# A Fourier tower: forward transforms by chunk pairs on 128 partitions, two sets of spectra, a quarter of the relu on GpSimd, and a read-out in token layout

**Profile.** How to read it: one execution, slowest core, us unless ns; L and a number is a source line. 1 busy time by engine, 2 the same in 40 slices (tenths; PEclk the granted TensorE clock), 3 DMA queues, 4 the chain that set the end, 5 groups by cost and what they waited for, 6 DMA issues and landing times.

```text
span 1804.0 us, 55653 instructions
## 1 busy us (share of the span) xinstructions
PE 1482.3 (82%) x23398; PEld 1096.1 (61%) x23398; DVE 1094.3 (61%) x1716; ACT 962.9 (53%) x1460; POOL 115.2 (6%) x143
## 2 busy tenths in 40 slices
PE   6889995788799884788899856887999862686998
PEld 6778882556578762556787732666777610665444
DVE  1358887464388785563588765543788831753555
ACT  1334334684477655872676637854777511322565
POOL 0010100110000000100101001100000003000000
PEclk9889997698699995897899976985999976685999
DMA  3026689996289999992599999972799966100551
GB/s 134 3 75 237 212 309 264 251 257 212 96 299 365 318 329 277 260 283 87 202 344 342 353 283 267 272 245 97 262 342 350 370 219 186 44 1 30 166 169 35
DMA packets 170157, 398.95 MB, mean 221 GB/s; under 512 B 22768, under 2 KB 25328, under 8 KB 156848
## 3 DMA queue, kind: packets, MB, share of 16 engines
q1 hardware_dynamic: 162224, 344.99, 57.9%
q0 software_dynamic: 7680, 50.34, 11.1%
HBM read 267.23 MB, written 128.06 MB: 219 GB/s over the span
## 4 chain that ended last, share of the span: by engine, by line
PE 57%; DMA 21%; DVE 6%; issue 6%; ACT 5%; SPq 4%; DVEq 0%; ACTq 0%
PE bank L746 10%; PE bank L760 10%; PE bank L709 7%; DMA area_o<-u_scratch 6%; PE bank L722 5%; DMA area_v<-u_scratch 5%; DMA u_scratch<-area_v 5%; PE bank L737 4%; DMA u_scratch<-area_x 4%; PE bank L770 3%; PE bank L918 3%; PE bank L941 3%; SPq L436 2%; PE bank L765 2%; PE bank L698 2%
## 5 line engine op out<-in xcount | busy, mean ns | idle before, releaser
L746 PEld LDWEIGHTS bank<-gi,area_pt 96*64 96x64 f32 x4096 | 225.8, 138 | 56.2 <-issue 48.7
L746 PE MATMUL bank<-gi,area_pt 96*64 96x128 f32 x4096 | 240.6, 276 | 8.6 <-ACT area_pt L999 7.8
L1161 DVE COPY area_x<-bank 128x288 f32<-128x288 f32 (+1 forms) x128 | 73.2, 572 | 203.9 <-PE bank L709 142.6
L1031 ACT ACTIVATE area_o<-area_o,scf 128x512 f32<-128x512 f32 x192 | 139.0, 805 | 56.4 <-DMA area_o<-u_scratch 39.6
L1179 DVE BATCH_NORM_STATS2 stats<-area_v 128x6 f32<-128x512 f32 x256 | 159.1, 677 | 7.5 <-ACT area_v L1005 7.5
L1179 DVE BATCH_NORM_STATS2 stats<-area_x 128x6 f32<-128x512 f32 x256 | 158.8, 677 | 4.2 <-ACT area_x L1005 4.2
L1031 ACT ACTIVATE area_v<-area_v,scf 128x512 f32<-128x512 f32 x192 | 139.7, 806 | 23.8 <-DMA area_v<-u_scratch 23.8
L1161 DVE COPY area_pt<-bank 96x384 f32<-96x384 f32 (+1 forms) x192 | 107.6, 594 | 71.1 <-PE bank L746 55.1
L1005 ACT ACTIVATE area_v<-bank,wb_now 128x512 f32<-128x512 f32 x128 | 80.9, 683 | 113.9 <-PE bank L770 65.4
L760 PEld LDWEIGHTS bank<-fyi,area_x 64*128 64x128 f32 x2048 | 120.7, 189 | 31.4 <-issue 20.4
L760 PE MATMUL bank<-fyi,area_pt 64*128 64x128 f32 x2048 | 131.5, 278 | 5.1 <-DVE area_pt L1161 5.1
(11 more groups left out here) (191 smaller groups left out, 2309.0 us busy)
## 6 DMA issues: line engine op xcount, KB each, us to landing
u_scratch<-area_v SPq DMA_DIRECT2D x60, 1024.0 KB, 8.9
u_scratch<-area_x SPq DMA_DIRECT2D x60, 1024.0 KB, 9.9
area_v<-u_scratch SPq DMA_DIRECT2D x53, 1024.0 KB, 8.8
area_x<-u_scratch SPq DMA_DIRECT2D x53, 1024.0 KB, 8.1
area_o<-u_scratch POOLq DMA_DIRECT2D x48, 512.0 KB, 16.4
area_o<-u_scratch SPq DMA_DIRECT2D x48, 512.0 KB, 22.2
area_v<-u_scratch POOLq DMA_DIRECT2D x48, 512.0 KB, 18.9
area_v<-u_scratch SPq DMA_DIRECT2D x48, 512.0 KB, 21.5
```

The costliest lines, as they stand in the source:

```text
L746: mm = pe.matmul(ps[cols, k * P:(k + 1) * P], src[:, 4 * n + k, cols], gi[0:96, h * P:(h + 1) * P], start=True, stop=True)
L1031: done = act.activation(at, at, ACT.Relu, bias=scf[:, 16 + o:17 + o], scale=scf[:, o:o + 1])
L1161: return dve.tensor_copy(dst, src)
```

**Starting point.**

| what | us |
|---|---|
| median of 3 runs | 1800.4 (1799.3 to 1807.34) |
| the profiled execution, its own time | 1805.84 |
| the profiled execution, its span | 1804.0 |
| PE busy (matmul) | 1482.3, 82% of the span |
| DVE busy | 1094.3, 61% |
| ACT busy | 962.9, 53% |
| POOL busy | 115.2, 6% |

**Computes.**

```python
for i in range(4):
    x_ft = rfft2(v)                                  # v: 64 x 32 x 64 x 64
    out_ft[:, :, :12, :12]  = einsum('bixy,ioxy->boxy', x_ft[:, :, :12, :12], W1[i])
    out_ft[:, :, -12:, :12] = einsum('bixy,ioxy->boxy', x_ft[:, :, -12:, :12], W2[i])
    v = irfft2(out_ft) + einsum('bcxy,cd->bdxy', v, w_w[i]) + w_b[i]
    v = batch_norm(v, bn_g[i], bn_b[i])              # statistics over images and pixels
    if i < 3: v = relu(v)
h = squeeze(einsum('bcxy,cu->bxyu', v, q_w) + q_b)   # 32 channels -> 1
h = h + attention(layernorm(h))
h = h + experts(layernorm(h))
```

**Change tried.** The forward stage takes chunks by pairs. One transfer loads a quarter for both chunks of a pair on 128 partitions: buffer 0 holds the first half of the pixels' rows of both chunks, buffer 1 the second half. The x job contracts each half of the partitions for its own chunk, so a pair has its spectra only after both buffers; there are now two sets of spectra, used by turns, and the order is x(2), y(0), x(3), y(1). GpSimd takes the fourth 512-column block of each quarter for batch norm and relu, as max(x * scale, -bias), which leaves the bias out; a constant is added afterwards to the zero frequency before the mix. All loads are issued on the SyncE queue, and the load of the mix weights is issued after the y job of the last but one pair. The read-out multiplies by a 128 x 64 matrix per block, accumulating in PSUM, so that the result comes out in token layout; h_scratch with its stores and loads is gone.

```diff
-FWD_PAIR = y_jobs(0) + x_jobs(2) + y_jobs(1) + x_jobs(3)
+FWD_PAIR = x_jobs(2) + y_jobs(0) + x_jobs(3) + y_jobs(1)
...
-        spec = [area_p, area_o[:, COLS:COLS + 4096]]
+        spec = [[area_t, area_s[:, 0:4096]], [area_p, area_o[:, COLS:COLS + 4096]]]
...
-            def load_forward(c, p, q):
-                src = block_of(c).rearrange("n (x o) w -> (n x) (o w)", x=XQ)
-                at = oh * COLS + q * QUART
-                eng.dma_start(v_fwd[p][oh * S:(oh + 1) * S, q * QUART:(q + 1) * QUART], src[:, at:at + QUART])\
-                   .then_inc(f_in[oh][p][q], 16)
...
+                def load_forward(c, q):
+                    pair, at = c // 2, c % 2 * COLS + q * QUART
+                    src = u_dram[2 * pair:2 * pair + 2].rearrange("c n (x o) w -> (c n x) (o w)", x=XQ)
+                    sp.dma_start(v_fwd[c % 2][:, q * QUART:(q + 1) * QUART], src[:, at:at + QUART]).then_inc(f_in[c % 2][q], 16)
...
+                stored_up_to(0, 0)
+                stored_up_to(1, 0)
+                stop_for(sp, "sp", stage_cp, m * STAGED + STAGED)
+                for q in range(4):
+                    load_forward(0, q)
...
+                stored_up_to(0, PAIRS - 1)
+                stop_for(sp, "sp", stat_done, m * (16 * CHUNKS) + 16 * (CHUNKS - 1))
+                for q in range(4):
+                    if q:
                         store(INV_LAST, before, PAIRS - 1, 1, q)
+                    load_forward(1, q)
...
+                pe_done(fwd_pair(m, PAIRS - 2), FWD_PAIR, place(FWD_PAIR, "yd", 1, 1, 1))
+                weights(m)
...
-                for o in range(4 * q, 4 * q + 4):
+                for o in range(4 * q, 4 * q + 3):
                     at = v_fwd[c % 2][:, o * 512:(o + 1) * 512]
-                    done = act.activation(at, at, ACT.Relu, bias=scf[:, 16 + o:17 + o], scale=scf[:, o:o + 1])
+                    o += c % 2 * 16
+                    done = act.activation(at, at, ACT.Relu, bias=scf[:, C + o:C + o + 1], scale=scf[:, o:o + 1])
...
-                forward_loads(pool, "pool", m, 1, (lambda: None,) * 3)
+                for c in range(CHUNKS):
+                    for q in range(4):
+                        stop_for(pool, "pool", f_in[c % 2][q], m * (16 * PAIRS) + (c // 2 * 16 + 16))
+                        o = 4 * q + 3
+                        at = v_fwd[c % 2][:, o * 512:(o + 1) * 512]
+                        o += c % 2 * 16
+                        pool.tensor_scalar(at, at, scf[:, o:o + 1], scf[:, 2 * C + o:2 * C + o + 1], ALU.mult, ALU.max)\
+                            .then_inc(v_pool, 1)
...
-                for g in range(4):
-                    n = 4 * c + g
...
-                    for j in range(4):
-                        mm = pe.matmul(bank[n % BANKS][32 * j:32 * j + 32, :], a32[:, :],
-                                       v_last[READ_BUF[c]][g][:, j * 512:(j + 1) * 512], start=True, stop=True)
+            for k in range(CHUNKS):
+                for q in range(4):
+                    if k >= 2:
+                        pe.wait_ge(fin_in[k - 2][q], 16)
+                    v = v_last[k][q].rearrange("p (n b e y) -> p n b e y", n=4, b=BQ, e=B2)
+                    for n in range(4):
+                        for e in range(B2):
+                            at = (4 * q + n) * S
+                            mm = pe.matmul(bank[k][e * S:(e + 1) * S, 0:BQ * S], a_read[:, at:at + S], v[:, n, :, e],
+                                           start=(q == 0 and n == 0), stop=(q == 3 and n == 3))
                     mm.then_inc(read_mm, 1)
```

More of the change, by code:

```diff
@@ L45 @@
 V_ACT = 2 * 4 * CHUNKS
-BN_STEPS = 16
+BN_STEPS = 18
 BN_EPS = 1e-5
@@ L67, in x_jobs @@
 def x_jobs(c):
-    return [("xd", c, r, oh) for r in range(4) for oh in range(2)]
+    return [("xd", c, r, k) for r in range(4) for k in range(2)]
 def y_jobs(c):
@@ L95 @@
 INV_LAST = inverse_jobs(0) + inverse_jobs(1, last=True)
-SEGS = (FIELD, FWD_FIRST, FWD_PAIR, FWD_LAST, MIX, INV_FIRST, INV_PAIR, INV_LAST)
-AFTER_X = (FWD_PAIR, FWD_LAST)
+SEGS = (FIELD, FWD_FIRST, FWD_SECOND, FWD_PAIR, FWD_LAST, MIX, INV_FIRST, INV_PAIR, INV_LAST)
+AFTER_X = (FWD_SECOND,)
+AFTER_XY = (FWD_PAIR, FWD_LAST)
 GROUP = {"xd": 2, "yd": 4, "mix": 4, "out": 4}
@@ L153, in bank_free @@
         return 1, j - 3
+    if any(seg is s for s in AFTER_XY) and j < 4:
+        return 1, j - 1
     return j % 2, j // 2 + 1
@@ L228, in build @@
         pick_c = sb("pick_c", P)
-        row_c = sb("row_c", 16)
-        sc_diag = sb("sc_diag", 32)
-        scf = sb("scf", 32)
+        row_c = sb("row_c", C + 1)
+        sc_diag = sb("sc_diag", 3 * C)
+        scf = sb("scf", 3 * C)
+        offset = sb("offset", 1)
         xs = area_x
@@ L256, in build @@
         v_last.append([area_s[:, 512:512 + QUART], area_s[:, 512 + QUART:512 + 2 * QUART],
[L257 to L260, removed]
+                       area_x[:, COLS:COLS + QUART], area_x[:, COLS + QUART:COLS + 2 * QUART]])
+        v_last.append(v_last[0][0:3] + [area_t[:, 0:QUART]])
+        v_last.append(v_last[0][3:4] + v_last[1][0:3])
+        v_last.append(v_last[1][3:4] + v_last[2][0:3])
+        READ_BY_ACT = (0, 2, 4, 6, 7)
+        READ_BY_DVE = (1, 3, 5)
+        a_read = pw
         h = area_t[:, 2048:4096]
@@ L299, in build @@
         wc_in = sem("wc_in")
-        f_in = [[[sem(f"f_in{h}{p}{q}") for q in range(4)] for p in range(2)] for h in range(2)]
+        f_in = [[sem(f"f_in{p}{q}") for q in range(4)] for p in range(2)]
+        v_pool = sem("v_pool")
+        dc_added = sem("dc_added")
         g_in = sem("g_in")
@@ L322, in build @@
         tail_in = sem("tail_in")
-        fin_in = [sem(f"fin_in{k}") for k in range(2, CHUNKS)]
+        fin_in = [[sem(f"fin_in{k}{q}") for q in range(4)] for k in range(2, CHUNKS)]
+        a_in = sem("a_in")
         read_mm = sem("read_mm")
@@ L529, in _ @@
                     store(INV_LAST, before, PAIRS - 1, 0, q)
[L531 to L536, removed]
-                        store(INV_LAST, before, PAIRS - 1, 1, q)
-                def third():
-                    for dst, src in ((wconv[:, :], w_bd[bass.ds(m + 1, 1)]), (gi[0:96, :], c_gi[bass.ds(m + 1, 1)])):
-                        sp.dma_start(dst, src.rearrange("a p n -> (a p) n")).then_inc(wc_in, 16)
@@ L543, in _, with stored_up_to @@
-                forward_loads(sp, "sp", m, 0, (first, second, third))
-                weights(m)
+                def load_forward(c, q):
+                    pair, at = c // 2, c % 2 * COLS + q * QUART
+                    src = u_dram[2 * pair:2 * pair + 2].rearrange("c n (x o) w -> (c n x) (o w)", x=XQ)
+                    sp.dma_start(v_fwd[c % 2][:, q * QUART:(q + 1) * QUART], src[:, at:at + QUART]).then_inc(f_in[c % 2][q], 16)
+                def stored_up_to(c, i):
+                    for q in range(4):
+                        stop_for(sp, "sp", v_out[c][q], m * (16 * PAIRS) + (16 * i + 16))
@@ new lines, in _ @@
+                stored_up_to(0, 0)
[3 more added lines that the diff above has]
+                    load_forward(0, q)
+                sp.dma_start(gx[:, :], c_g[bass.ds(m, 1)].rearrange("a p n -> (a p) n")).then_inc(g_in, 16)
+                store(INV_LAST, before, PAIRS - 1, 1, 0)
+                stored_up_to(0, PAIRS - 1)
+                stop_for(sp, "sp", stat_done, m * (16 * CHUNKS) + 16 * (CHUNKS - 1))
@@ new lines, in _ @@
+                for q in range(4):
+                    if q:
+                        store(INV_LAST, before, PAIRS - 1, 1, q)
+                    load_forward(1, q)
+                for dst, src in ((wconv[:, :], w_bd[bass.ds(m + 1, 1)]), (gi[0:96, :], c_gi[bass.ds(m + 1, 1)])):
+                    sp.dma_start(dst, src.rearrange("a p n -> (a p) n")).then_inc(wc_in, 16)
+                stored_up_to(1, PAIRS - 1)
+                for c in range(2, CHUNKS):
+                    for q in range(4):
+                        if c < 4:
+                            pe_done(at_fwd(m), FWD_FIRST, place(FWD_FIRST, "xd", c - 2, q, 1))
+                        else:
+                            pe_done(fwd_pair(m, c // 2 - 2), FWD_PAIR, place(FWD_PAIR, "xd", 2 + c % 2, q, 1))
+                        load_forward(c, q)
@@ L547, in _, with load_last @@
                     load(v_inv[0], 0, 0, q)
+                pe_done(fwd_pair(m, PAIRS - 2), FWD_PAIR, place(FWD_PAIR, "yd", 1, 1, 1))
+                weights(m)
                 inverse(m)
-            def load_last(k, quarters=range(4)):
+            def load_last(k, *quarters):
                 for q in quarters:
-                    if k == 3 and q == 2:
-                        sp.wait_ge(pe_job, pe_last + group_no(INV_LAST, place(INV_LAST, "out", 0, 3, 3)) + 1)
-                    sp.dma_start(quarter(v_last[READ_BUF[k]][q], 0), stored(READ_ORDER[k], q)).then_inc(fin_in[k - 2], 16)
+                    sp.dma_start(quarter(v_last[k][q], 0), stored(READ_ORDER[k], q)).then_inc(fin_in[k - 2][q], 16)
             pe_last = N_ALL.pe - size(INV_LAST).pe
```

(156 more changed lines are left out.)

60 lines of the change are left out of this document (11 added, 49 removed).

**Predicted.** DMA was taken to pace the forward stages before, and PE after, at about 107 us. From 1800 us, 57 us in forward stages and 38 us in the read-out were subtracted, giving 1705 us, between 1660 and 1752.

**Effect.** Faster: a run takes 6.4% less time than it did.

The kernel after takes 1687.48 us (median of 4 runs, 1683.85 to 1691.47) against 1803.87 us for the kernel before in the same job: a ratio of 0.9363, 95% interval 0.9326 to 0.94, faster. Medians here are of all executions and ratios only of those in the faster of the chip's two states, so the two can differ a little. The profiled execution spans 1682.1 us, 121.9 us less than the one of before.

What follows compares the result with a forecast made beforehand.

Steps and rivals of the forecast that it cites:

- 57 us in the forward stages: Three forward stages, taken as 140, 134 and about 134 us, each fall to 117 us, giving up some 57 us.
- 38 us in the read-out: Read-out, 1454.6 to 1531.4 us before: small stores and reloads of h go, the first norm starts earlier; gain 38 us.
- Loads set the pace, and whole 128-partition transfers lift it: Forward stages: DMA paces at 271 GB/s with 64-partition halves; loads across all partitions go at 350 GB/s, 104 us.
- The rate forecast, 350 GB/s: Forward loads were expected to reach the 350 GB/s of whole 128-partition blocks in the last inverse stage.
- The second set of spectra lets the next x transform run early: Forward stages: the next x transform can run before the pair's y transforms; no size given.
- PE becomes the limit, at 117 us a stage: Forward stages: PE's unchanged work, about 107 us, limits, plus about 10 us at the start while stores fill the queues.
- GpSimd keeps up at under 1 us an operation: Forward stages: GpSimd's 32 operations each cost under 1 us, at the pace of its copies (1728 columns in 1.63 us).
- The relief of ScalarE: Forward stages: ACT drops a quarter of 128 relus at 0.805 us, some 26 us, to about 72 us.
- about 5 us a chunk, 40 us in all: Read-out matmuls: twice the streaming work per chunk, two column groups side by side, priced from 56 matmuls in 8.75 us.
- The overlap: Read-out: the first row norm can begin after six chunks, overlapping the remaining matmuls; part of the 38 us gain.

**Why the prediction was right in its direction and range, and where its terms were off.**

The forecast was 1705 us, between 1660 and 1752; the time is 1687.5. The sum named two gains, 57 us in the forward stages and 38 us in the read-out; they measured 79.0 and 25.4, and 16.1 us came from a place that was not in the sum, the inverse stages. So 95 us were forecast, and by the profiled executions it was 121.9. That the time came so near the forecast is in part luck, as the errors go both ways.

**Loads set the pace, and whole 128-partition transfers lift it: right, and this is the main cause.** With the changed loads split into two transfers of 64 partitions on the same queue, and nothing else touched, the kernel took 1819.3 us against 1687.5, a ratio to before of 1.006: all of the gain was gone. Split into equally many transfers of 512 KB that each reach 128 partitions, it took 1692.4 us. So the reach of a transfer decides, and neither its size nor the number of transfers. Before, the chain that ended last in the second stage waited for single loads as long as these:

```profile
700.81 28.71 DMA area_o<-u_scratch
...
777.82 25.33 DMA area_v<-u_scratch
```

In the same stage after, no load stands in that chain. The rate forecast, 350 GB/s, was low: in the first 70 us of the second stage after, the loads ran at 390 GB/s with the DMA busy 0.97 of the time, against this row of the same stage before:

```profile
695.00:805.00 110.00, 88.20 (x1243) 56.63 (x1232) 60.05 (x81) 88.32 (x136) 12.24 (x24) 0.84 1.02 261
```

The DMA is as busy in one as in the other; the busy share doesn't tell a full rate from a low one, only the GB/s does. The Trainium skill, "SBUF — State Buffer", section "Door 1: The DMA port swizzle (why `[64,N]` ≈ `[32,N]`)", gives a reason, which no run here shows by itself: 64 partitions from 0 or from 64 on reach eight of the sixteen DMA ports of SBUF; and the section "Can I just issue two DMAs to hit both halves?" adds that "The only way to hit all 16 ports is one transfer spanning all 128 partitions." The traces agree in direction, though the rate fell to two thirds and not to half: halves went at 246 GB/s on one queue and, in the kernel before, at 261 on two, against 385 for equally large transfers over 128 partitions.

**The second set of spectra lets the next x transform run early: named, but given no price; without it there was no gain in these stages.** With the wide loads kept and both y transforms put back ahead of the next two x transforms, the three forward stages took 424.1 us, as long as before (425.3), and the kernel 1771.3. A pair is loaded as one, so neither chunk's spectra are ready before both x transforms; with two x transforms in a row TensorE then waits about 5 us a pair for the last of VectorE's transposes, and runs on behind that wait at a lower granted clock. (The old kernel's own order, y and x in turns, was not run with the wide loads.) The new order by itself gains nothing over the old kernel either: with the old loads (halves on two queues) and the relu on ScalarE, but the new order, the forward stages took 435.4 us. Loads that come in time and an order that hides the transposes are needed together.

**PE becomes the limit, at 117 us a stage: right in kind, and in size by luck.** The stages took 113.8 to 117.2 us. In their middle TensorE is busy 90% of the time (33.9 of 37.6 us from 677.8 us on in the second), at one chunk every 12.5 us, and the chain there alternates between TensorE and VectorE. But 117 was 107 us of TensorE's own work and 10 for a start in which stores still fill the queues. The work fell to 94 us, at a granted clock of 0.94 against 0.86 (the clock alone would make 106.8 us into 98, an estimate from these rows), and the idle time was about 21 us. In the first 30 us of the second stage TensorE was busy 16.5, and the chain there is ScalarE's relus, 36 of them back to back, and in the third stage GpSimd's operations and a load, not stores. The 57 us missed for another reason: the stages of before were taken as 134 to 140 us by windows set by eye. From the copy of the batch-norm scales, with which a stage can begin, to the first matmul of the mix, which ends it, they were 141 to 143, which alone is some 17 of the missing 22 us (425.3 less 408).

**GpSimd keeps up at under 1 us an operation: wrong price, right end.** The pace of a plain copy was taken for a two-step operation with scales from memory. It costs twice the bound, 2.07 us:

```profile
L1499 POOL TENSOR_SCALAR area_v<-area_v,scf 128x512 f32<-128x512 f32 x48 | 99.3, 2073 | 20.5 <-DMA area_v<-u_scratch 20.5
```

That is 8.3 us for a chunk's four, under the 12.5 us that TensorE needs, so it can hold up only the first chunks of a stage, as it did in the third. The relief of ScalarE is worth 28 us: with the whole relu on ScalarE the kernel took 1715.5 us.

**The read-out, 38 us: too much by 12.6.** The failing step is "about 5 us a chunk, 40 us in all". Each matmul of this program shows as two records (256 in the old read-out, for 128 issued), and the 56 records were taken for 56 matmuls. The old chunk of 32 records thus already took 5.0 us (8.75 / 56 x 32), not half that. The new shape takes 7.3 us a chunk, less than twice that, 58.4 us for eight where 40 were forecast: it is TensorE that ends the read-out, and no longer stores and reloads. The overlap came true: the row norm of the first half ran from 1402.5 to 1415.2 us, beside the matmuls, which ended at 1415.8.

**The inverse stages, 16 us: not foreseen.** In the first two inverse stages of before GpSimd issues its half of the next stage's first loads long before SyncE reaches its own half (at 591.0 against 660.5 us in the first), while stores and reloads of the inverse stage still run. GpSimd's timeline, and the chain that ended last, of before:

```profile
591.01 2.06 POOL L393 DMA_DIRECT2D area_o<-u_scratch  x4 [0.74 <-POOL area_s L1492]
```

```profile
594.53 21.04 DMA u_scratch<-area_v
...
616.32 11.59 DMA u_scratch<-area_v
628.00 7.68 DMA area_v<-u_scratch
```

A store of 1 MB, 8.9 us in the median of the page of before, took 21 us, and the DMA moved 252 GB/s from 595 to 615 us where it had moved 385 in the 20 us before; TensorE went idle for 4 us of 20. The third inverse stage has no forward stage behind it, and took 237.0 us, and so do all three without a second queue (the kernel after and four variants with one queue: 235 to 240 us each); variants with full or half loads on two queues had 242 to 251 us in the first two and 235 to 238 in the third. So the second queue cost the inverse stages, and one queue gives that back; that it did so by its early issue is read from the trace, as no run issued GpSimd's loads later.

**What to carry to other kernels.**

When the DMA's busy share is near 1 and its GB/s is well below what another stage of the same kernel reaches, look at how many partitions each transfer spans before looking at queues or sizes: one transfer over 128 partitions was worth over 100 us here against two of 64 on one queue. A layout that makes loads wide may tie together pieces of work that had been independent; the loads pay only if the order of the work is re-cut so that the engines between them still overlap. And count a trace's records against the instructions the program issues before pricing a new shape from them.

**What the runs showed of the hardware that was not expected.**

Two queues shorten the forward stages with narrow transfers and not with wide ones: with halves these stages took 485.2 us on one queue and 435.4 on two, with full loads 372.6 and 375.2. But while the loads ran, halves went only some 5% faster on two queues (255 to 271 GB/s) than on one (236 to 260), and the inverse stages took 26 us longer with two (738.6 against 712.4). Part of the 50 us may be the earlier issue from GpSimd; that was not separated.

A GpSimd memset can hold a VectorE instruction for its whole length. In the read-out after, a tensor_scalar of 128 x 16 that usually takes 0.17 us took 3.09 us, and ended with the memset that had begun before it, at 1412.4 us. VectorE's and GpSimd's timelines:

```profile
1409.36 3.09 DVE L1312 TENSOR_SCALAR stats<-stats 128x16 f32<-128x16 f32 x1
```

```profile
1408.91 3.51 POOL L1506 MEMSET area_v<- 64x4096 f32 x1 [3.39 <-PE bank L787]
```

The Trainium skill, "SBUF — State Buffer", section "SBUF: two separate sides", calls the pair of ports that GpSimd shares with some VectorE operations an exclusive lock: whoever starts first has it for the whole instruction. These lines agree. Two reductions (128 x 1024) that began while a memset ran, at 1402.5 and 1416.3 us, took their usual 1.22 us, so not every operation is held. Here TensorE was still busy with the read-out, so that stall cost nothing, nor did one of 1.80 us at 1403.8; but one more came after the read-out (1.80 us at 1417.6), on the path; the rest of the kernel is 1.6 us longer than before, which may be this.
